# A vision transformer block: the patch convolution ordered by sixths of its contraction, and the last expert rows placed by one-hot products

**Profile.** How to read it: one execution, slowest core, us unless ns; L and a number is a source line. 1 busy time by engine, 2 the same in 40 slices (tenths; PEclk the granted TensorE clock), 3 DMA queues, 4 the chain that set the end, 5 groups by cost and what they waited for, 6 DMA issues and landing times.

```text
span 310.0 us, 5791 instructions
## 1 busy us (share of the span) xinstructions
PE 250.0 (81%) x1639; PEld 154.9 (50%) x1639; DVE 178.7 (58%) x488; ACT 110.4 (36%) x243; POOL 99.5 (32%) x92
## 2 busy tenths in 40 slices
PE   3999983043688198999999999999999999999700
PEld 1785552032555045556575565556655565555500
DVE  0057359999757884735510656666566656666423
ACT  0053356995446127334252423232232332323000
POOL 8100000000000310353432354564545545465420
PEclk9999797555559789999999999999999999999975
DMA  7960000000000044007401788998888987788344
GB/s 232 303 241 0 1 0 0 1 2 0 0 2 1 0 143 133 2 0 268 149 1 50 257 269 273 259 316 296 256 233 266 319 287 223 242 240 295 64 118 137
DMA packets 19963, 45.57 MB, mean 147 GB/s; under 512 B 3735, under 2 KB 10276, under 8 KB 19950
## 3 DMA queue, kind: packets, MB, share of 16 engines
q1 hardware_dynamic: 13248, 37.87, 35.2%
q0 software_dynamic: 6032, 7.01, 10.6%
q10 hardware_dynamic: 670, 0.53, 0.6%
HBM read 42.44 MB, written 5.43 MB: 154 GB/s over the span
## 4 chain that ended last, share of the span: by engine, by line
PE 69%; DVE 18%; DMA 5%; ACT 3%; issue 2%; POOL 1%; ACTq 0%; SPq 0%; POOLq 0%; DVEq 0%
PE ps L1078 7%; PE ps L1095 7%; PE ps L1112 6%; PE ps L1118 5%; PE ps L1083 4%; PE ps L1102 4%; PE ps L1091 4%; PE ps L836 3%; PE ps L1002 3%; DMA pos<-in_pos_table 3%; PE ps L866 3%; PE ps L970 2%; PE ps L1045 2%; PE ps L966 2%; PE ps L969 2%
## 5 line engine op out<-in xcount | busy, mean ns | idle before, releaser
L505 POOL DMA_INDIRECT xt<-z_rows,at x28 | 29.9, 1069 | 17.6 <-issue 7.2
L473 POOL PARTITION_ALL_REDUCE gm<-am x10 | 4.6, 459 | 93.5 <-DVE am L1361 14.6
L1542 DVE SCALAR_TENSOR_TENSOR inner<-ps,cur,silu_g 128x464 f32<-128x464 f32 x26 | 18.1, 696 | 26.5 <-PE ps L1096 16.2
L515 POOL DMA_INDIRECT sums_low<-yrow,at x13 | 20.6, 1582 | 32.9 <-DVE yrow L1550 32.9
L738 ACT ACTIVATE xT<-ps 128x256 f32<-128x256 f32 x26 | 10.0, 384 | 57.1 <-PE ps L1045 57.1
L510 POOL DMA_INDIRECT sums_up<-yrow,at x13 | 20.7, 1589 | 17.7 <-ACT cur L759 16.1
L746 ACT ACTIVATE silu_g<-ps 128x464 f32<-128x464 f32 x26 | 14.5, 557 | 29.3 <-PE ps L1096 20.0
L826 PE MATMUL ps<-idle 128*128 128x512 bf16 x61 | 18.6, 469 | 7.6 <-DVEq L1427 6.5
L1078 PE MATMUL ps<-b_gu,xT 128*128 (+1 forms) x52 | 23.5, 575 | 0.6 <-issue 0.6
L1497 DVE TENSOR_TENSOR one_hot<-place,slot_b 96x1152 bf16<-96x1152 bf16 x16 | 21.5, 1347 | 3.3 <-issue 3.3
L1096 PE MATMUL ps<-s_gu,xT 128*64 128x464 f32 x52 | 23.0, 565 | 0.0
(11 more groups left out here) (245 smaller groups left out, 542.8 us busy)
## 6 DMA issues: line engine op xcount, KB each, us to landing
b_gu<-in_w_gate_up SPq DMA_DIRECT2D x14, 696.0 KB, 5.5
s_gu<-in_w_gate_up SPq DMA_DIRECT2D x13, 696.0 KB, 4.0
b_d<-in_w_down SPq DMA_DIRECT2D x13, 384.0 KB, 6.3
s_d<-in_w_down SPq DMA_DIRECT2D x13, 384.0 KB, 5.6
xp<-in_patches SPq DMA_DIRECT2D x6, 288.0 KB, 9.6
sh_gu<-in_ws_gu SPq DMA_DIRECT2D x2, 696.0 KB, 11.4
sums_low<-zrow POOLq DMA_DIRECT2D x1, 1008.0 KB, 6.7
sh_d<-in_ws_down SPq DMA_DIRECT2D x2, 384.0 KB, 13.2
```

Source lines behind the costliest of these rows:

```text
L505: pool.indirect_dma_start(xt[:, j, :], None, z_rows[:, :], bass.IndirectOffsetOnAxis(at[:, j:j + 1], 0), bounds_check=last_x, oob_is_err=F ...
L515: pool.indirect_dma_start(sums_low[:, :], bass.IndirectOffsetOnAxis(at[:, 3:4], 0), yrow[:, 1, :], None, bounds_check=last_low, oob_is_err ...
```

**Starting point.**

| what | value |
|---|---|
| median of 3 runs | 312.57 us |
| profiled execution, its own time | 311.83 us |
| span of its trace | 310.0 us |
| TensorE busy | 250.0 us (81%) |
| VectorE, ScalarE, GpSimd busy | 178.7, 110.4, 99.5 us |
| last product of the convolution ends | 25.7 us after the start |
| last statistics of `h` end | 26.9 us |
| last product of the last pass ends | 295.2 us |

**Reference program.**

```python
def _L0_tok_ref(pixel_values, conv_w, conv_b, pos_table):
    ...
    patches = lax.conv_general_dilated(pixel_values, conv_w, window_strides=(PATCH, PATCH), padding='VALID', dimension_numbers=('NCHW', 'OIHW', 'NCHW'))
    patches = patches + conv_b[None, :, None, None]
    embeddings = patches.reshape(B, HIDDEN, nb_h * nb_w).transpose(0, 2, 1)
    pos_ids = _position_ids(nb_h, nb_w)
    pos_emb = pos_table[pos_ids]
    return embeddings + pos_emb[None, :, :]
...
        def moe_forward(hidden_states, Wg, e_bias, W_gate_up, W_down, Wsg, Wsu, Wsd):
            ...
            xb = x[token_buf].reshape(E, CAP, H)
            gu = jnp.einsum('ech,ehf->ecf', xb, W_gate_up)
            g, u = jnp.split(gu, 2, axis=-1)
            inter = jax.nn.silu(g) * u
            yb = jnp.einsum('eci,eih->ech', inter, W_down)
            yb = yb * w_buf.reshape(E, CAP, 1)
            routed = jnp.zeros((T, H), x.dtype).at[token_buf].add(yb.reshape(E * CAP, H))
            shared = jax.nn.silu(x @ Wsg) * (x @ Wsu) @ Wsd
            return (routed + shared).reshape(B, S, H)
...
    h = _L0_tok_ref(x, L0_tok_conv_w, L0_tok_conv_b, L0_tok_pos_table)
    h = h + _L0_attn_ref(_layernorm(h, axis=-1), L0_attn_w_in, L0_attn_w_out)
    h = h + _L0_ffn_ref(_layernorm(h, axis=-1), L0_ffn_Wg, ...)
    return h
```

**Modification.** Start: pixels and weights are put side by side on the host in one array, so that chunk c of the contraction (all 576 tokens' pixels and the 192 weights, 384 KB) comes in one transfer. TensorE works chunk by chunk into six PSUM banks open at once, one for each tile of tokens; the products for position and bias come last. ScalarE copies one tile at a time, and makes a one-element activation early. Two of GpSimd's memsets go to VectorE, which also makes a table `token_of`, five operations of 128x128.

End: the last pass's two items are not scattered. VectorE compares the item's token numbers with `token_of`, which gives one-hot matrices (five tiles of 128x128 per item), and TensorE multiplies them with the item's rows `yrow` into five PSUM banks; it also adds the third table read back, by identity products. The tables are read back once the scatters of the pass before have landed, two by SyncE's queue and the third by ScalarE's. VectorE's last addition reads PSUM.

```diff
@@ -46,6 +46,7 @@
 E, TOPK, CAP, INNER = 128, 6, 192, 464
 THIRDS = 3 * INNER
 GATE_BANKS, UP_BANKS = (0, 5), (1, 7)
+LAST_BANKS = (0, 1, 5, 6, 7)
 DOWN_PARTS = 4
 DOWN_ROWS = INNER // DOWN_PARTS
 UPPER_D = 128
...
@@ -129,7 +130,7 @@
     return [int(v) for v in np.searchsorted(edges, at, side="right")]
 
 
-def vit_tower(nc, patches, conv_w, conv_b, pos_table, w_in, w_out, w_gate, e_bias,
+def vit_tower(nc, patches, conv_b, pos_table, w_in, w_out, w_gate, e_bias,
               w_gate_up, w_down, ws_gu, ws_down, consts, out):
     steps = table_steps()
     z_rows = nc.dram_tensor("z_rows", [TOKENS + 1, XCOLS], F32).ap()
...
@@ -171,6 +172,7 @@
         minus_magic = keep("minus_magic", [128, 1])
         spare = keep("spare", [1, 1])
         idle = keep("idle", [128, 512], BF16)
+        token_of = keep("token_of", [128, SHARED_TILES + 1, ROWS])
         ps = ctx.enter_context(nc.psum_tensor("ps", [128, 8, 512], F32))
 
         def bank_b(i, n):
...
@@ -182,8 +184,7 @@
             def attn(name, shape, dt=F32):
                 return part.enter_context(nc.sbuf_tensor(name, shape, dt))
 
-            xp = attn("xp", [128, NT, PIX_CHUNKS, TT])
-            cw = attn("cw", [128, PIX_CHUNKS, D])
+            xp = attn("xp", [128, PIX_CHUNKS, NT * TT + D])
             pos = attn("pos", [SEQ + 1, D])
             z = attn("z", [TT, NT, D])
             zT = attn("zT", [HALF, 2, TOKENS])
...
@@ -257,6 +258,8 @@
         cur = moe("cur", [ROWS, 2])
         yrow = moe("yrow", [ROWS, 2, D])
         last = moe("last", [ROWS, 3, SHARED_TILES + 1, D])
+        ids_f = moe("ids_f", [128, 2])
+        slots = moe("slots", [128, 2, SHARED_TILES + 1, ROWS])
         sh_g = moe("sh_g", [ROWS, LAG, INNER])
         sh_u = moe("sh_u", [ROWS, LAG, INNER])
         sh_i = moe("sh_i", [ROWS, LAG, INNER])
...
@@ -272,9 +275,9 @@
             return sc[0:p, i:i + 1]
 
 
-        ld_conv, ld_pix, ld_const, ld_pos = sem("ld_conv"), [sem(f"ld_pix{i}") for i in range(NT)], sem("ld_const"), [sem(f"ld_pos{i}") for i in range(2)]
+        ld_pix, ld_const, ld_pos = [sem(f"ld_pix{i}") for i in range(PIX_CHUNKS)], sem("ld_const"), [sem(f"ld_pos{i}") for i in range(2)]
         ld_wi, ld_wo, ld_wg, ld_shared = sem("ld_wi"), sem("ld_wo"), sem("ld_wg"), sem("ld_shared")
-        zeroed, idle_ready = sem("zeroed"), sem("idle_ready")
+        zeroed, padded, idle_ready = sem("zeroed"), sem("padded"), sem("idle_ready")
         z_stored, w_stored, z_dummy = sem("z_stored"), sem("w_stored"), sem("z_dummy")
         consts_b = sem("consts_b")
         conv_done, h_ready = sem("conv_done"), sem("h_ready")
...
@@ -318,6 +321,7 @@
         noted = both("noted")
         xt_zeroed, at_ready = sem("xt_zeroed"), [sem(f"at_ready_{name}") for name in ("from_up", "from_low", "to_up", "to_low")]
         yy_done = sem("yy_done")
+        ids_ready, slots_ready, spread_done = sem("ids_ready"), sem("slots_ready"), sem("spread_done")
 
         last_loaded = [[sem(f"last_loaded_{a}_{name}") for name in ("upper", "rest", "small")] for a in range(2)]
         all_landed, pe_passed, pool_passed, act_passed = sem("all_landed"), sem("pe_passed"), sem("pool_passed"), sem("act_passed")
...
@@ -327,6 +331,12 @@
         def full_tiles(dram, a):
 
             return dram[a * 2 * ROWS:(a + 1) * 2 * ROWS, :].rearrange("(t p) d -> p t d", p=ROWS)
+
+        def read_back(engine, j, dram):
+
+            for a in range(2):
+                engine.dma_start(last[:, j, 2 * a:2 * a + 2, :], full_tiles(dram, a)).then_inc(last_loaded[a][j], 16)
+            engine.dma_start(last[:, j, SHARED_TILES, :], dram[TOKENS - ROWS:TOKENS, :]).then_inc(last_loaded[1][j], 16)
 
         def tiles_of(a):
 
...
@@ -351,9 +361,8 @@
 
         @block.sync
         def _(sp):
-            sp.dma_start(cw[:], conv_w).then_inc(ld_conv, 16)
-            for t in range(NT):
-                sp.dma_start(xp[:, t, :, :], patches[:, t, :, :]).then_inc(ld_pix[t], 16)
+            for c in range(PIX_CHUNKS):
+                sp.dma_start(xp[:, c, :], patches[:, c, :]).then_inc(ld_pix[c], 16)
             sp.dma_start(wi[:], w_in).then_inc(ld_wi, 16)
             sp.dma_start(wo[:], w_out).then_inc(ld_wo, 16)
             sp.dma_start(cst[:, 0:C_POS], consts[:, 0:C_POS]).then_inc(ld_const, 16)
...
@@ -426,20 +435,12 @@
             sp.nop()
             load_small_d(small)
 
-            sp.wait_ge(upper_added, 16 * passes + 16)
+            sp.wait_ge(upper_added, 16 * passes)
             sp.nop()
-
-            def read_back(j, dram):
-
-                for a in range(2):
-                    sp.dma_start(last[:, j, 2 * a:2 * a + 2, :], full_tiles(dram, a)).then_inc(last_loaded[a][j], 16)
-                sp.dma_start(last[:, j, SHARED_TILES, :], dram[TOKENS - ROWS:TOKENS, :]).then_inc(last_loaded[1][j], 16)
-
-            read_back(0, sums_up)
-            sp.wait_ge(lower_added, 16 * passes + 16)
+            read_back(sp, 0, sums_up)
+            sp.wait_ge(lower_added, 16 * passes)
             sp.nop()
-            for j in (1, 2):
-                read_back(j, sums_low[(j - 1) * SUM_ROWS:j * SUM_ROWS, :])
+            read_back(sp, 1, sums_low[0:SUM_ROWS, :])
             sp.wait_ge(last_added, 1)
             sp.dma_start(full_tiles(out, 0), last[:, 0, 0:2, :]).then_inc(stored[0], 16)
 
...
@@ -460,8 +461,6 @@
             pool.memset(am[:], 0.0).then_inc(zeroed, 1)
             pool.memset(magic[:], MAGIC).then_inc(zeroed, 1)
             pool.memset(minus_magic[:], -MAGIC).then_inc(zeroed, 1)
-            pool.memset(q_q[:], 0.0).then_inc(zeroed, 1)
-            pool.memset(aT[:], 0.0).then_inc(zeroed, 1)
             pool.memset(zrow[:], 0.0).then_inc(zeroed, 1)
 
             n = [0]
...
@@ -483,7 +482,7 @@
             all_max(9)
             all_max(10)
 
-            pool.wait_ge(zeroed, 6)
+            pool.wait_ge(zeroed, 4)
             pool.dma_start(z_rows[TOKENS:TOKENS + 1, :], zrow[0:1, :]).then_inc(z_dummy, 16)
             for rows, added in ((sums_up[TOKENS:SUM_ROWS, :], upper_added), (sums_low, lower_added)):
                 n_tiles = rows.shape[0] // TT
...
@@ -578,19 +577,6 @@
                         pool.sem_inc(pool_passed, 1)
                         add_lower()
 
-            pool.wait_ge(upper_added, 16 * passes)
-            pool.sem_inc(pool_passed, 1)
-            pool.wait_ge(at_ready[2], passes)
-            pool.wait_ge(y_ready[0], passes)
-            pool.sem_inc(pool_passed, 1)
-            add_upper()
-            pool.wait_ge(lower_added, 16 * passes)
-            pool.sem_inc(pool_passed, 1)
-            pool.wait_ge(at_ready[3], passes)
-            pool.wait_ge(y_ready[1], passes + 1)
-            pool.sem_inc(pool_passed, 1)
-            add_lower()
-
 
         @block.scalar
         def _(act):
...
@@ -599,7 +585,8 @@
             act.dma_start(wg[:], w_gate).then_inc(ld_wg, 16)
             act.dma_start(bias[:], e_bias.partition_broadcast(TT)).then_inc(ld_wg, 16)
 
-            act.wait_ge(zeroed, 6)
+            act.wait_ge(zeroed, 4)
+            act.activation(spare[:], zrow[0:1, 0:1], ACT.Identity)
 
             act.wait_ge(scaled, 1)
             act.activation(wi_q[:], wi[:], ACT.Identity, bias=magic[0:HALF, :], scale=col(WI_I, HALF)).then_inc(wi_shift, 1)
...
@@ -607,9 +594,9 @@
             act.activation(wo[:], wo[:], ACT.Identity, bias=magic[0:HALF, :], scale=col(WO_I, HALF)).then_inc(wo_shift, 1)
 
 
-            for i in range(3):
-                act.wait_ge(conv_done, i + 1)
-                act.activation(h[:, 2 * i:2 * i + 2, :], ps[0:TT, i, 0:2 * D].rearrange("p (a c) -> p a c", a=2), ACT.Copy).then_inc(h_ready, 1)
+            for t in range(NT):
+                act.wait_ge(conv_done, t + 1)
+                act.activation(h[:, t, :], ps[0:TT, t, 0:D], ACT.Copy).then_inc(h_ready, 1)
             act.wait_ge(var_ready, 1)
             act.activation(nrm[:, 1, :], nrm[:, 0, :], ACT.Sqrt).then_inc(std_ready, 1)
 
...
@@ -662,6 +649,7 @@
                 act.wait_ge(v_turned, i + 1)
                 act.activation(v_blk[:, 4 * i:4 * i + 4, :], bank_b(4 + i, 4 * D)[0:REP * SEQ, :].rearrange("p (b c) -> p b c", b=4), ACT.Copy).then_inc(vblk_ready, 1)
 
+            act.wait_ge(padded, 2)
             for p in range(PAIRS):
                 act.wait_ge(aT_done, p + 1)
                 act.activation(aT[:, p, :, :, 0:SEQ],
...
@@ -813,6 +801,8 @@
                 act.wait_ge(g_done[1], soon)
                 gated(1)
 
+            act.wait_ge(lower_added, 16 * passes)
+            read_back(act, 2, sums_low[SUM_ROWS:2 * SUM_ROWS, :])
             act.wait_ge(last_added, 2)
             act.dma_start(full_tiles(out, 1), last[:, 0, 2:SHARED_TILES, :]).then_inc(stored[1], 16)
             act.dma_start(out[SHARED_TILES * ROWS:TOKENS, :], last[ROWS - SHARED_REST:ROWS, 0, SHARED_TILES, :]).then_inc(stored[1], 16)
...
@@ -828,18 +818,18 @@
             pe.wait_ge(idle_ready, 1)
             keep_busy(BUSY_LOAD)
 
-            pe.wait_ge(ld_conv, 16)
```

(110 more changed lines are left out.)

**Forecast.** The prediction took TensorE to bound the start, and its products and one addition to set the end, with the read-back beside them. 312.6 - 2 (start) - 6.2 (end) = 304.4 us, between 301.5 and 308.5.

**After the run.** The kernel now needs 2.8% less time.

The changed kernel takes 303.59 us (median of four executions from 302.21 to 308.12 us), against 312.37 us for the kernel before, run beside it: a ratio of 0.9717 with a 95% interval from 0.964 to 0.9794. The execution of 308.12 us counts as a slow one and is left out of the ratio. The profiled execution took 302.6 us, and its span is 300.8 us, 9.2 us less than the 310.0 us of before.

The account below looks back on a forecast made before the run.

Parts of the forecast that it names:

- The loop between the ends stays as it is: Middle of the kernel: the loop of expert passes was taken as untouched by the change, with no gain or loss counted.
- The first product comes about 2 us earlier: Start: TensorE's first product, which waited 3.76 us for 864 KB, needs only 384 KB and begins about 2 us earlier.
- later chunks land ahead of TensorE: Start, convolution: the chunks after the first should arrive before TensorE needs them; no separate size was given.
- TensorE bounds the start: Start: once pixels come, TensorE works without a pause until the last tile; 2 us won in all.
- the table load and the five operations: Start: ScalarE's table load of 1.28 us leaves the way; VectorE gets five small operations, nearly 1 us.
- The end wins 6.2 us: End: 11.5 us from the last rows to the last addition become about 5.2 us plus hand-overs; 6.2 us won.
- The terms of TensorE's work: End: 10 products each for upper item, lower item and identity, 0.18 us per instruction; 0.8 + 3.6 us on the path.
- the scatter 3.5 us and the read-back about 4: End: scatter issued at 290.42 lands near 294 us, tables back near 298, beside TensorE's work.
- The way to end slower: Convolution: TensorE keeps its first 12 instructions' pace (4.12 us), ending about 11 us later; slower by over 1% had chance 0.02.
- Its price of 317 us: Whole kernel: the time forecast if TensorE's 84 convolution instructions ended about 11 us later, more than the end wins.
- the sum: Whole kernel: 312.6 us less 2 at the start and 6.2 at the end gives 304.4 us.

Follow-up runs that it names:

- kernel with the very same start: The changed kernel with the third table read back by SyncE's queue, behind the second, instead of ScalarE's: 305.81 us, against 312.13 us for the kernel before.

**Why the prediction was right.**

The main cause of the shorter time is the end of the kernel. The last pass's rows are no longer scattered to memory and waited for before the tables are read back; the read-back hangs on the scatters one pass earlier and runs beside the last products. From the first of the last eight down products of the upper item to the end of the span it took 19.20 us before and 13.78 us after, 5.4 of the 9.2 us by which the two traces differ. With the end changed alone the kernel took 307.1 us against 312.1. The start gave 2.5 us more in the traces (the projection of q, k, v begins at 29.44 us instead of 31.92); with the start changed alone the ratio was 0.9912 (0.9878 to 0.9946), 1.7 to 3.8 us.

Point by point:

- *The time.* Forecast 304.4 us in a range from 301.5 to 308.5; measured 303.6. That the two lie so close is in part luck. Between the two traces the start won 2.5 us where 2 were forecast, the end 5.4 where 6.2 were, and 1.2 us came from the clock, which the forecast left out: the errors cancel in part.
- *The loop between the ends stays as it is.* It does: from the router's first product to the last pass all eight traces need 173.35 to 173.44 us.
- *The first product comes about 2 us earlier, since 384 KB are enough for it instead of 864 KB, and later chunks land ahead of TensorE.* It began at 5.44 us instead of 7.69, and the 72 instructions of the convolution ran on from there without a wait. The second half holds only for a slow beginning: in this trace the first 15 instructions took 0.32 us each and the later ones 0.163. In a kernel with the very same start, whose first 12 ran at 0.163 us each, TensorE waited 0.97 us for the second chunk.
- *TensorE bounds the start, so that the start wins the 2 us by which the first product moves: the step that was wrong in its reason.* TensorE did better than forecast and was no longer the bound. Its convolution ended 3.8 us earlier: 2.25 by the earlier first product, and most of the rest because the instructions for position and bias no longer stand between the tiles (before, a tile's 14 instructions took 2.61 us from start to start, 0.186 us each, against 0.163 in an unbroken row). But the statistics of `h` began only when VectorE's own queue let them, at 22.75 us. That queue hangs on the input weights, which land at 16.5 us, then on their maximum, their rounding on ScalarE and VectorE, and on the five small operations for `token_of` (0.68 us on the chain). The kernel with the very same start shows it most plainly: its convolution ended 1.2 us sooner, at 20.70 us, and the statistics began at 22.61 us, 0.14 us sooner, as the input weights had landed 0.13 us sooner. The gain at the start, 2.5 us, is therefore what both chains together allow. Each was shown to be needed: without the early table load (1.28 us) the projection started at 31.21 us though the convolution ended as early as 21.92 us; with the convolution's old order it started at 31.40 us though the table was loaded early. The two memsets that went to VectorE had no part: they were over at 4.3 us, and on GpSimd before at 8.8 us, ahead of the input weights either way. The forecast had named the table load and the five operations as costs, but not that their queue would be the limit; its 2 us came near the 2.5 by luck. The Trainium skill, page "ScalarE: Activation LUTs", section "What ACT_TABLE_LOAD costs", states 1283 ns for a load; these traces agree, with 1.28 us. It adds about 1380 ns of drain for a switch, which the chain without the early load does not show: the activation follows the load at once, at 20.72 us after 19.42 + 1.28, on an engine that had stood still before the load.
- *The end wins 6.2 us, as 11.5 us from the last rows to the last addition shrink to 5.2.* It won 5.4. From the last rows to the end of the last addition it took 11.5 us before and 5.1 after, and the rows themselves came 1.0 us later, counted from the first of the upper item's last eight down products, since ten one-hot instructions now stand ahead of them: 6.1 us in place of the 5.2. The terms of TensorE's work were right: 10 instructions of the upper item ahead of the last down product, 10 for the lower item, 10 with the identity, at 0.16 to 0.18 us each. What was mis-sized is the transfers beside them. The prediction gave the scatter 3.5 us and the read-back about 4 after its landing; the scatter took 4.00 us and the last part of the read-back landed 5.1 us after it (295.81 after 290.67). So the transfers ended last, by a little: TensorE waited 0.40 us for them. With the third table moved to the same queue as the second, the way from the scatter's landing to the end took 11.13 us instead of 10.13, and TensorE's wait was 1.97 us: the read-back sets the end, not TensorE. The Trainium skill, page "DMA: Bandwidth & Descriptors", section "Issuing engines are not separate DMA queues", says that issuing from several engines saves only the sequencers' time to start the transfers, which is usually small beside the transfers themselves. Here it was 1.0 us, because three issues of 0.36 to 0.47 us stood in line on a chain that ended last.
- *The forecast left out the clock.* The traces differ by 1.7 us in the projection: its first 32 instructions took 9.68 us before, in which the granted clock was at 0.50 (1.2 GHz) from about 33 to 36 us, and 7.99 us after, at 1.00 (2.4 GHz) throughout. Some of it was given back before the router, where 25 filler products took 8.43 us instead of 7.24, so that from the projection to the router the gain is 1.2 us. This is no sure part of the change. A kernel with the very same start had its clock at 0.50 from about 28 to 35 us. One with the old order, where TensorE did the old work within about 0.5 us of the old times, had it at 1.00 in the projection, though at 0.50 from about 7.3 to 10.7 us. So of the 9.2 us between the two traces 5.4 are the end, 2.5 the start, and 1.2 the state of the clock. How much of the last is in the medians, which are 8.8 us apart, is not shown.
- *The way to end slower, TensorE at the pace of its first 12 instructions over the whole convolution,* did not occur: only the first 15 of 72 instructions were slow, and all took 14.37 us. Its price of 317 us was also not worked out with the sum: with the first product 2 us earlier, as the sum has it, the same 11 us give about 315 us.

What stays open is what makes the clock fall in some executions. With 24 filler products in place of 16 after the convolution the times lay between 302.55 and 305.76 us, against 302.21 to 308.12 without, and the medians were 304.0 and 303.6 us: no better. Nor were the parts of the changed end taken apart, but for the second queue: what placing the rows by products is worth without the identity products and with the additions left on VectorE was not run.

**What to carry to other kernels.**

When a chain at the end of a kernel goes over memory twice (scatter, wait, read back), take the last step's share out of it: keep its rows on the chip, place them with one-hot products in PSUM, and let the read-back hang on the step before. When one wait is shortened, look for the next chain that ends at the same instruction; here the convolution's 3.8 us were worth 2.5, as VectorE's queue came next, and the small operations put into that queue for the far end were paid at the start (0.68 us). Transfers that end last can gain from two queues, even where each issue costs under half a microsecond: here it was 1.0 us.

**What the runs showed of the hardware.**

- TensorE's clock in a stretch of full work differed between executions with the same instructions before it. Of the eight traces four had it at half for some microseconds in the projection and four did not; the first 32 instructions took 7.99, 9.68, 10.47 or 11.17 us. For the changed kernel with the third table read back by the same queue as the second, 303.36 us went with a mean clock of 0.915 and 307.35 us with 0.898. The clock does not explain every difference, though: with 24 filler products 302.55 us went with 0.911 and 305.09 us with 0.915. A single trace must not be read as the kernel's clock.
- The convolution's first instructions differed as well. With the same instructions up to there, 15 of the 72 took 0.32 us each in the changed kernel's trace, 18 in the one with 24 filler products later on, and none in the one with a single queue at the end; nearly all others took 0.163 us. The Trainium skill, page "TensorE: Matmul & The Clock Gate", section "What's actually happening", says that the same kernel runs a different number of products at the low clock at its start from run to run; these counts agree. The rows give the granted clock there as 1.00 at either pace, except in the trace with the old order, where they give 0.50 from 8 to 10 us at 0.32 us each.
- The same adding scatter of 128 rows of 768 bytes took between 3.52 and 5.35 us from issue to landing. In four of the five traces with the changed end and two queues, the last interval less this scatter is 9.69 to 9.89 us: there the variation of the end was that of the scatter. In the fifth, with the end changed alone, it is 10.44 us, as the last part of a table landed 4.70 us after its issue, against 4.0 to 4.3 us in the others.
